# The second layer norm applied by ScalarE row by row instead of by GpSimd over a half

**Profiler page.** How to read it: one execution, slowest core, us unless ns; L and a number is a source line. 1 busy time by engine, 2 the same in 40 slices (tenths; PEclk the granted TensorE clock), 3 DMA queues, 4 the chain that set the end, 5 groups by cost and what they waited for, 6 DMA issues and landing times.

```text
span 873.4 us, 17667 instructions
## 1 busy us (share of the span) xinstructions
PE 695.8 (80%) x6201; PEld 472.9 (54%) x6201; DVE 584.9 (67%) x1463; ACT 454.7 (52%) x656; POOL 570.5 (65%) x698
## 2 busy tenths in 40 slices
PE   2768862887279897999899889898888787988887
PEld 0446741665157654765576367645764555455344
DVE  6655773898479747984698469955996468557021
ACT  1203310772158655766476646763685367557643
POOL 0146467549983999299939994899569974664400
PEclk9958776998589999999899999999999989999999
DMA  6241206004000412030303030313000200020132
GB/s 78 57 57 46 40 12 97 1 2 76 0 1 2 57 43 50 2 52 25 75 3 51 25 73 2 50 27 73 2 2 25 71 4 2 25 70 5 25 85 61
DMA packets 60841, 31.73 MB, mean 36 GB/s; under 512 B 42644, under 2 KB 55636, under 8 KB 60756
## 3 DMA queue, kind: packets, MB, share of 16 engines
q1 hardware_dynamic: 59280, 30.59, 18.4%
q10 hardware_dynamic: 1476, 0.01, 0.2%
HBM read 20.09 MB, written 10.50 MB: 35 GB/s over the span
## 4 chain that ended last, share of the span: by engine, by line
POOL 36%; PE 26%; DVE 17%; issue 11%; ACT 6%; DMA 2%; ACTq 0%; POOLq 0%; SPq 0%; DVEq 0%
POOL st L489 9%; POOL h L520 3%; PE psum L1175 3%; PE psum L1170 2%; POOL z L526 2%; POOL z L527 2%; PE psum L1026 2%; POOL normed L533 2%; PE psum L1182 2%; DVE bn L817 2%; POOL st L507 2%; POOL zn L503 2%; PE psum L1155 2%; DVE kmx L833 2%; POOL st L481 2%
## 5 line engine op out<-in xcount | busy, mean ns | idle before, releaser
L489 POOL TENSOR_TENSOR st<-st,neg_half 128x16 f32<-128x16 f32 x48 | 145.2, 3026 | 3.8
L480 POOL TENSOR_TENSOR st<-bn 128x16 f32<-128x16 f32 x48 | 18.4, 383 | 179.2 <-DVE bn L817 179.1
L604 ACT ACTIVATE gelu<-psum,b_col 128x512 f32<-128x512 f32 x128 | 85.2, 683 | 36.5 <-PE psum L1142 20.5
L918 DVE TENSOR_TENSOR ge_lo<-gelu,ge_hi 128x1024 f16<-128x1024 f32 x64 | 80.1, 1261 | 8.2 <-ACT ge_hi L609 8.0
L938 DVE TENSOR_TENSOR h<-psum,h 128x512 f32<-128x512 f32 x32 | 22.0, 689 | 92.4 <-PE psum L1182 92.1
L817 DVE BATCH_NORM_STATS2 bn<-h 128x6 f32<-128x64 f32 x512 | 70.7, 211 | 7.7 <-ACT h L563 7.4
L1170 PE MATMUL psum<-hid_a,ew 128*128 128x512 f32 x128 | 68.9, 621 | 7.8 <-ACT wide L623 7.2
L590 ACT ACTIVATE sp<-z 128x1024 f16<-128x1024 f32 x16 | 16.9, 1055 | 108.9 <-POOL z L527 75.0
L1175 PE MATMUL psum<-hid_b,ew 128*128 128x512 f32 x128 | 68.4, 625 | 6.4 <-ACT hid_a L614 6.4
L1141 PE MATMUL psum<-fT,w_hh 128*128 128x512 f16 x128 | 52.4, 409 | 25.4 <-ACT gelu L604 21.3
L1125 PE MATMUL psum<-ident,sp 128*128 128x128 f16 x512 | 42.2, 240 | 36.5 <-DVE sp L898 31.9
(11 more groups left out here) (207 smaller groups left out, 1963.3 us busy)
## 6 DMA issues: line engine op xcount, KB each, us to landing
ew<-expert_w SPq DMA_DIRECT2D x64, 129.0 KB, 2.0
out<-h SPq DMA_DIRECT2D x64, 128.0 KB, 2.4
xpad<-in_x SPq DMA_DIRECT2D x8, 288.0 KB, 5.7
xpad<-in_x SPq DMA_DIRECT2D x8, 272.0 KB, 4.4
xpad<-in_x SPq DMA_DIRECT2D x8, 256.0 KB, 6.5
expert_w<-sp SPq DMA_DIRECT2D x2, 1024.0 KB, 10.9
xpad<-in_x SPq DMA_DIRECT2D x8, 240.0 KB, 6.8
consts<-in_constants SPq DMA_DIRECT2D x1, 230.0 KB
```

Source lines behind the costliest of these rows:

```text
L489: link(pool.tensor_tensor(s[:, 7, :], s[:, 6, :], neg_half[:, 0:HT], ALU.pow))
L604: act.activation(gelu[:, u % 2, f, :], psum[:, b, :], ACT.Gelu, bias=b1_col[:, f:f + 1]).then_inc(freed[b], 1)
L918: dve.tensor_tensor(ge_lo[:, u % 3, :, :], gelu[:, u % 2, :, :], ge_hi[:, u % 3, :, :], ALU.subtract).then_inc(ge_low, 1)
```

**Old kernel.**

| | before |
|---|---|
| time, median of 3 | 882.22 us (878.41 to 882.88) |
| the profiled execution's own time | 875.2 us |
| its span in the profile | 873.4 us |
| mean granted TensorE clock | 0.919 |
| PE busy | 695.8 us (80%) |
| DVE busy | 584.9 us (67%) |
| POOL busy | 570.5 us (65%) |
| ACT busy | 454.7 us (52%) |
| chain that ended last, by engine | POOL 36%, PE 26%, DVE 17%, issue 11%, ACT 6% |

**Reference program.**

```python
def layernorm(x, g, b):
    mu = jnp.mean(x, axis=-1, keepdims=True)
    var = jnp.mean((x - mu) ** 2, axis=-1, keepdims=True)
    return (x - mu) * jax.lax.rsqrt(var + EPS) * g + b
...
h = h0 + attention(layernorm0(h0), ...)              # fx, simplified
h2 = layernorm(fx, ln2_g, ln2_b)
m = gelu(h2 @ W1 + b1) @ W2 + b2
return m + fx
```

**Modification.**

`norm2` on POOL no longer touches `z`. It makes a shift, -mean/sigma, with one 128x16 instruction, and signals `n2_shift`; for this the mean is made with -0.5 in place of 0.5. `split2` on ACT waits for that and for `fx_added`, then applies `Identity(scale * z + shift)` in place to each of the half's 16 rows, an instruction of 128x64 each with the row's scale and shift as per-partition operands, signals `n2_ready`, waits for its own signal, and goes on with the split as before.

```diff
-LN_STEPS = {0: 11, 2: 7, 3: 7}
+LN_STEPS = {0: 11, 2: 6, 3: 7}
+ROW_NORMS = (2,)
...
-                pool.tensor_tensor(s[:, 0, :], s[:, 1, :], c[:, HALF, :], ALU.mult)
+                pool.tensor_tensor(s[:, 0, :], s[:, 1, :], neg_half[:, 0:HT] if kind in ROW_NORMS else c[:, HALF, :], ALU.mult)
...
             def norm2(im, g):
                 link, s = statistics(2, im, g)
-                pool.wait_ge(fx_added, 2 * im.i + (g + 1))
-                link(pool.tensor_tensor(half(z[:, :], g), half(z[:, :], g), spread(s, 0), ALU.subtract))
-                pool.tensor_tensor(half(z[:, :], g), half(z[:, :], g), spread(s, 7), ALU.mult).then_inc(n2_ready, 1)
+                pool.tensor_tensor(s[:, 1, :], s[:, 0, :], s[:, 7, :], ALU.mult).then_inc(n2_shift, 1)
...
             def split2(im, g):
                 if isinstance(im.i, int) and im.i == 0:
                     act.wait_ge(experts_out, 48)
+                act.wait_ge(n2_shift, 2 * im.i + (g + 1))
+                act.wait_ge(fx_added, 2 * im.i + (g + 1))
+                s = st[2]
+                for t in range(HT * g, HT * g + HT):
+                    ins = act.activation(tiles(z[:, :])[:, t, :], tiles(z[:, :])[:, t, :], ACT.Identity,
+                                         scale=s[:, 7, t:t + 1], bias=s[:, 1, t:t + 1])
+                ins.then_inc(n2_ready, 1)
                 act.wait_ge(n2_ready, 2 * im.i + (g + 1))
```

More of the change, by code:

```diff
@@ L286, in tower_kernel @@
         q_step, k_step, q_exp, k_exp = sem("q_step"), sem("k_step"), sem("q_exp"), sem("k_exp")
-        fx_added, n2_ready, hi2, lo2 = sem("fx_added"), sem("n2_ready"), sem("hi2"), sem("lo2")
+        fx_added, n2_ready, n2_shift, hi2, lo2 = sem("fx_added"), sem("n2_ready"), sem("n2_shift"), sem("hi2"), sem("lo2")
         ge_high, ge_low = sem("ge_high"), sem("ge_low")
```

**Estimate beforehand.** POOL, DVE, ACT and PE hand on each image in fixed order, with POOL setting the end around the second norm. Gains of 6 x 1.0 + 2 x 4.5 = 15 us turn 882 into 867, predicted 868 us, range 854 to 882.

**After the run.** Change in run time: +2.1%.

The changed kernel takes 899.19 us in the median of 4 runs (897.38 to 900.76); the kernel before took 881.29 us beside it. The ratio is 1.0206 with a 95% interval of 1.0171 to 1.0242: about 18 us slower, where 868 us was forecast. The profiled executions lie further apart than the medians, with spans of 896.7 and 873.4 us.

The account below looks back on a forecast made before the run.

Parts of the forecast that it names:

- The price of a row: Second norm on ACT: 195 ns for a 64-element row, 16 rows 3.1 us against POOL's 3.9 us.
- the forecast's own sum: Whole kernel: 1.0 us gained in each of six images, 4.5 us in each of the last two, 15 us together.
- The strongest other side: Second norm: rows cost 300 ns, 16 take 4.8 us, split 0.7 us later in six images, about 888 us; slower 0.12.
- That ACT's own convolution output, not POOL, starts the second half's rows: Second half: shift ready near 510.5, but ACT's convolution output lasts until 513.49, so rows run 513.5 to 516.6.
- That the first half costs nothing: First half of the second norm: no cost term; its POOL passes going helps bring the second half's shift 3.7 us earlier.
- That every image gains: Second norm, all eight images: six gain 1.0 us each, the last two 4.5 us each.
- That POOL's relief is worth about 15 us with rows of 3.1 us: POOL loses 7.6 us of passes per image; most does not reach the end, 15 us in all, 882 becomes 867.

**Why the forecast was wrong.**

The main cause: a row on ACT, 128x64 with the scale and the shift as per-partition operands, takes 427 ns, and 16 of them, which overlap a little, take 5.40 us for a half, 338 ns each on average. These rows stand in series with work that PE waits for, and they cost about 47 us in all, more than the 29 us that the relief of POOL gives. With the rows taken out, and so no norm applied at all, the kernel took 849.06 us (0.967 of the kernel before), with them 899.19 us (1.021).

**The price of a row was the step that failed.** The forecast took 0.90 ns per element and 137 ns fixed from two groups of plain copies, and came to 195 ns a row and 3.1 us a half. It put the operands at nothing, and the overlap of neighbours too. With plain copies as rows one took 242 ns, with a scale operand 335, with scale and shift 427: each operand added 92 or 93 ns. At the three prices 16 rows took 2.43, 3.92 and 5.40 us, and the ratio to the kernel before was 0.976, 0.990 and 1.021. With these edits the sign of the change turned on this one price. The page before had a hint of it: the gelu with a bias operand took 683 ns, the copy of the same size 597. Put into the forecast's own sum, 5.40 us makes six images 1.3 us longer and the last two 2.2 us shorter each, about 885 us in place of 867; the other 14 us or so are not in that sum and belong to the steps below, which were not priced one by one. The Trainium skill's page "ScalarE: Activation LUTs", under "What ACT_TABLE_LOAD costs", gives 186 ns + 0.833 ns per element for immediate operands, some 93 ns more for each pointer operand, and an overlap of about 93 ns between neighbours. This case's three prices agree with that within 3 ns.

**The strongest other side was named rightly, and sized too small.** It said that rows of 300 ns would lead to 888 us. The mechanism, a late split with the gelus queued behind it, is what the trace shows at the second half; the rows took 338 ns each on average, and the time was 899 us.

**That ACT's own convolution output, not POOL, starts the second half's rows: right.** In a steady image POOL's shift was ready at 529.65, ACT's first row came at 537.34, right after that output. The forecast then had 1.0 us gained in each of six images; with 5.40 us of rows PE's wait for the gelu grew from 2.81 to 3.81 us.

**That the first half costs nothing: wrong.** The forecast's sum has no term for it, and no reason was given. But DVE takes its part of the split ahead of adds that free a bank for PE, so a late split reaches PE by way of DVE: 1.50 us of waiting in a steady image. With rows for the first half alone, the second back on POOL, PE waited 3.13 us there in a steady image, some 1.7 us of which go with a DVE subtraction that took longer beside POOL's passes, and the kernel came out 0.46% slower than before; with rows for the second half alone, 1.46% slower.

**That every image gains: wrong.** The forecast compared the rows with POOL passes that ACT had waited for. In the first image ACT had waited for a transfer and POOL was long done, so nothing was there to replace: the lag was 13.3 us by its second half, 2.5 of which come from the transfer's own landing. Between the fourth and fifth image, where a pause of PE had hidden POOL's passes, another 7.8 us were added. The last images did gain, as forecast, but 6.8 us to the end and not 9.

**That POOL's relief is worth about 15 us with rows of 3.1 us: right in sum, by luck in its parts.** From the kernels with 16 rows in 2.43 us (0.976) and in 3.92 us (0.990), a line through the two gives an estimate of 0.982 at 3.1 us, about 866 us and near the 868 forecast. With 2.43 us the forecast's sum gives 20 us; 2.4%, or 21 us, was measured. But the parts were others. In the profile with plain copies as rows the first image's split started 5.2 us later than in the kernel before, where the sum had a gain. From the second image's split to the third's 5.1 us were won, from the third's to the seventh's 1.3 us an image, where the sum had 1.7, and 10.2 us behind that, as the sum had it. Without rows the gain was 29 us.

**The clock, which the forecast's sum of durations did not hold.** In the kernel before, PE ran at a mean granted clock of 0.70 of 2.4 GHz from 520 to 525 us, right behind its wait of 2.81 us, and two convolution matmuls took 1.91 us. With plain copies as rows it waited 0.85 us, the clock stayed at 1.00, and the same two took 1.02 us. Over the whole profiled execution the mean was 0.919 before, 0.928 with plain rows, 0.929 with one operand and 0.909 in the change. What this is worth in the total was not measured: with plain rows PE's wait was 1.96 us shorter in this image, but an image only 1.3 us shorter on average from the third to the seventh. That the clock gate of TensorE follows how busy the array was, between 1.2 and 2.4 GHz, is stated in the Trainium skill's "TensorE: Matmul & The Clock Gate", Part 1. The rows here show two such levels, in the kernel before a clock of 0.50 from 520 to 522 us and of 1.00 from 523 us, and the lower one behind PE's longer waits in most images.

**What to carry to other kernels.**

Price an instruction from a group with the same kinds of operands, not only the same engine and size: for many short instructions the fixed part is the price, and here two operands made it 427 ns instead of 242. Before work is moved from an engine that is waited for to the engine that waits, check image by image whether that wait is there at all; where the receiver had waited for something else, or not at all, the moved work comes at full price. And follow each engine's fixed order one step further: the delayed output may hold up another engine's next step, as DVE's adds did here.

**What the runs showed of the hardware that was not expected.**

Behind a longer wait PE's clock is often halved for what follows. Behind a wait of 2.33 us (rows with one operand) two 128x512 convolution matmuls took 1.02 us; behind 2.81 us (the kernel before) and 3.81 us (the change) they took 1.91. The mean granted clock in a stretch of 5 us behind the wait, before, changed and with plain rows (start and end, length, busy us of PE, PEld, DVE, ACT and POOL with instruction counts, then the granted clock, DMA share and GB/s):

```profile
520.00:525.00 5.00, 5.00 (x31) 2.94 (x30) 4.00 (x7) 4.75 (x7) 4.69 (x5) 0.70 0.00 0
```
```profile
545.00:550.00 5.00, 5.00 (x24) 2.81 (x23) 4.72 (x8) 4.55 (x7) 0.00 (x0) 0.53 0.00 0
```
```profile
518.00:523.00 5.00, 3.84 (x32) 2.58 (x31) 3.98 (x7) 4.82 (x8) 4.92 (x4) 1.00 0.09 26
```

The length of the wait does not decide it alone. One image later the same two matmuls ran at the full clock behind waits that were no shorter, in the kernel before and in the change:

```profile
609.96 0.39 PE L1141 MATMUL psum<-fT,w_hh 128*128 128x512 f16 x1 [2.83 <-ACT gelu L604]
...
610.62 1.02 PE L1014 MATMUL psum<-xpad,conv_w 128*96 128x512 f32 x2
```
```profile
636.92 0.39 PE L1147 MATMUL psum<-fT,w_hh 128*128 128x512 f16 x1 [3.84 <-ACT gelu L610]
...
637.58 1.02 PE L1020 MATMUL psum<-xpad,conv_w 128*96 128x512 f32 x2
```

So a change in a wait can bring a change of the clock with it, which differs from image to image. It may be part of why the time rose faster from rows with one operand to rows with two than from none to one; how much was not measured.

GpSimd and VectorE took longer side by side. With the second half's norm on POOL and the first half's on ACT, a 128x1024 subtraction on DVE took 2.92 us where it took 1.25 us in the kernel before, and the two POOL passes beside it took 2.87 and 2.76 us where they took 1.90. Another DVE subtraction of that size ran just ahead. The four took 5.8 us together, from 511.65 to 517.47, where their lengths alone add up to 6.3 us: little was won by running them at once. The Trainium skill's "GPSIMD Engine Reference", section 8, says that the two engines share SBUF interfaces and contend where a DVE instruction has two SBUF inputs, as this subtraction has; the durations agree with that.
